# Moving the weight fold of the third block into the first, and reordering the start and end of the routed block

**Profiler page.** How to read it: one execution, slowest core, us unless ns; L and a number is a source line. 1 busy time by engine, 2 the same in 40 slices (tenths; PEclk the granted TensorE clock), 3 DMA queues, 4 the chain that set the end, 5 groups by cost and what they waited for, 6 DMA issues and landing times.

```text
span 254.4 us, 4334 instructions; the slowest of 8 cores (252.7 to 254.4 us)
## 1 busy us (share of the span) xinstructions
PE 230.2 (90%) x1535; PEld 190.4 (75%) x1535; DVE 170.3 (67%) x360; ACT 156.9 (62%) x307; POOL 134.9 (53%) x172
## 2 busy tenths in 40 slices
PE   7999999997899994989898999989999699999971
PEld 7888778886476663668576554668999699999970
DVE  3984593878678999777475332583548876777764
ACT  6559777227457884785247988745776167456521
POOL 5146393456139765568760545576546175586202
PEclk9999999999999998999999999999999999999998
DMA  6996000000000000005996000000007427330001
GB/s 169 335 326 233 1 3 0 0 3 0 3 3 0 1 0 0 1 3 129 303 340 221 0 0 3 1 3 0 1 3 249 135 115 243 116 138 3 1 0 41
DMA packets 3333, 19.88 MB, mean 78 GB/s; under 512 B 1008, under 2 KB 1264, under 8 KB 2032
## 3 DMA queue, kind: packets, MB, share of 16 engines
q1 hardware_dynamic: 3312, 19.61, 24.3%
HBM read 19.34 MB, written 0.26 MB: 77 GB/s over the span
## 4 chain that ended last, share of the span: by engine, by line
PE 61%; DVE 18%; ACT 8%; POOL 6%; issue 5%; POOLq 1%; DVEq 0%; ACTq 0%
PE ffn_bank L83 7%; PE ffn_bank L85 7%; PE ffn_bank L84 7%; PE attn_bank L83 5%; PE attn_bank L96 4%; PE attn_bank L85 4%; PE attn_bank L84 3%; PE ffn_bank L96 3%; PE attn_bank L1142 3%; PE attn_bank L1124 3%; POOL all_w_lo L324 2%; POOL ffn_h_lo L1302 2%; DVE ffn_square_up L1427 2%; DVE ffn_pair L490 2%; DVE ffn_h L521 1%
## 5 line engine op out<-in xcount | busy, mean ns | idle before, releaser
L85 PE MATMUL ffn_bank<-ffn_xT_hi,all_w_lo 128*128 128x256 f32 (+2 forms) x136 | 39.4, 290 | 0.0
L324 POOL TENSOR_TENSOR all_w_lo<-all_w,third_w_hi 128x512 fp32r<-128x512 f32 x16 | 22.4, 1433 | 14.9 <-ACT third_w_hi L320 14.9
L324 POOL TENSOR_TENSOR all_w_lo<-all_w,ffn_w_hi 128x512 fp32r<-128x512 f32 x16 | 22.0, 1408 | 13.3 <-ACT ffn_w_hi L320 13.3
L439 ACT ACTIVATE ffn_h_hi<-ffn_h 128x512 fp32r<-128x512 f32 x16 | 10.1, 632 | 28.2 <-DVE ffn_h L521 28.2
L85 PEld LDWEIGHTS ffn_bank<-ffn_xT_hi,all_w_lo 128*128 128x128 f32 (+1 forms) x136 | 25.4, 187 | 0.5
L1302 POOL TENSOR_TENSOR ffn_h_lo<-ffn_h,ffn_h_hi 128x512 fp32r<-128x512 f32 x14 | 18.6, 1330 | 10.3 <-ACT ffn_h_hi L1358 10.2
L83 PE MATMUL ffn_bank<-ffn_xT_hi,ffn_w_hi 128*128 128x256 f32 x64 | 18.4, 287 | 2.0 <-DVE ffn_h L521 2.0
L894 POOL TENSOR_TENSOR attn_at<-attn_at,attn_tri 128x256 f32<-128x256 f32 (+1 forms) x12 | 10.9, 917 | 17.4 <-ACT attn_at L953 17.4
L524 DVE TENSOR_TENSOR ffn_h_lo<-ffn_h,ffn_h_hi 128x512 fp32r<-128x512 f32 x16 | 11.7, 733 | 11.2 <-ACT ffn_h_hi L439 11.2
L83 PE MATMUL ffn_bank<-ffn_xT_hi,third_w_hi 128*128 128x256 f32 x64 | 18.3, 286 | 0.3 <-POOL all_w_lo L324 0.3
L84 PE MATMUL ffn_bank<-ffn_xT_lo,third_w_hi 128*128 128x256 f32 x64 | 18.1, 283 | 0.0
(11 more groups left out here) (376 smaller groups left out, 765.3 us busy)
## 6 DMA issues: line engine op xcount, KB each, us to landing
all_w<-w SPq DMA_DIRECT2D x8, 1536.0 KB, 8.9
all_w<-w SPq DMA_DIRECT2D x1, 3216.0 KB, 18.1
attn_staged<-w SPq DMA_DIRECT2D x3, 512.0 KB, 7.7
all_w<-w SPq DMA_DIRECT2D x1, 1024.0 KB, 20.0
all_x<-x SPq DMA_DIRECT2D x2, 256.0 KB, 3.6
attn_staged<-w SPq DMA_DIRECT2D x1, 280.0 KB, 5.2
out<-all_x SPq DMA_DIRECT2D x2, 128.0 KB, 1.7
all_carry<-carry SPq DMA_DIRECT2D x1, 0.5 KB, 8.6
```

The costliest lines, as they stand in the source:

```text
L85: return pe.matmul(out, w_lo, x_hi, start=False, stop=stop, skip_group_check=True)
L324: return eng.tensor_tensor(self.lo[:, at, cols], self.staged[:, at, cols], self.hi[e % len(self.hi)][:, cols], ALU.subtract)
```

**Old kernel.**

| | us |
|---|---|
| time before, median of 3 (lowest, highest) | 256.06 (255.84, 256.11) |
| the profiled execution's own time | 256.15 |
| its span on the slowest core | 254.4 |
| first block up to the routed block's first products, on this core | 0 to 67.1 |
| routed block, first expert-choice product to last output product | 67.1 to 115.2 |
| VectorE busy in 74 to 111 us (37 us) | 32.8 |
| TensorE busy in 74 to 111 us, its granted clock there | 31.2, 0.95 of full |

**Reference program.**

```python
# routed feed-forward block (16 experts, 8 chosen, inner width 64 -> 128 -> 64)
shared = x2 @ sw1.T * _sqrelu(x2 @ swg.T) @ sw2.T
xl = x2 @ Wdown.T
probas = jax.nn.sigmoid(x2 @ Wg.T)
_, idx = jax.lax.top_k(probas + biases, K)
p = jnp.take_along_axis(probas, idx, axis=-1)
p = p / p.sum(-1, keepdims=True) * SCALE
...
for e in range(E):
    ye = xl @ rw1[e].T * _sqrelu(xl @ rwg[e].T) @ rw2[e].T
    acc = acc + w_dense[:, e:e + 1] * ye
out = shared + acc @ Wup.T

# attention block: q and k go through a layernorm of each head after gamma and beta
def _feature_map(x, gamma, beta):
    return _layer_norm(x * gamma + beta)
```

**Change tried.** It does four things. The three parts of `fold` leave VectorE's routed loop and go into the first block: parts 0 and 1 behind `RA`, part 2 behind the last `M`; gamma and beta are loaded ahead of the attention weights, and the objects are made earlier for that. At the start of the routed block TensorE turns the expert probabilities between the two halves of the low-rank product, VectorE makes the choice before `xs`, and the token weights are turned and split one step earlier, without the four clock-keeping matmuls. The shared expert's output products move from the final loop to behind the down products of the items 14 and 15. One of six clock-keeping matmuls at the end goes.

```diff
 def routed_ffn(...):
-        FOLD_AT = (4, 7, 10)
-        @block.sync
-        def _(sp):
-            sp.wait_ge(prep.s_turned, 1)
-            folded.load(sp, gamma_dram, beta_dram)
@@ ScalarE
             for n in range(ITEMS2 + 2):
+                if n == 1:
+                    act.wait_ge(s_wTf, 1)
+                    act.activation(wT_hi[:, :], misc[0:2 * E2, :], ACT.Copy).then_inc(s_wThi, 1)
                 if n < ITEMS2:
...
-                if n == 1:
-                    act.wait_ge(s_wTf, 1)
-                    act.activation(wT_hi[:, :], misc[0:2 * E2, :], ACT.Copy).then_inc(s_wThi, 1)
@@ VectorE
-            dve.wait_ge(s_xhi, 1)
-            dve.scalar_tensor_tensor(xs[:, :], x_hi[:, :], keep_x[:, 0:1], xl_bank[:, :], ALU.mult, ALU.add)\
-               .then_inc(s_xs, 1)
...
             choose()
             weigh()
+            dve.wait_ge(s_xhi, 1)
+            dve.scalar_tensor_tensor(xs[:, :], x_hi[:, :], keep_x[:, 0:1], xl_bank[:, :], ALU.mult, ALU.add)\
+               .then_inc(s_xs, 1)
...
                     dve.engine_nop().then_inc(s_qu, 1)
+                    dve.wait_ge(s_wThi, 1)
+                    dve.wait_ge(s_const, 1)
+                    dve.scalar_tensor_tensor(ws[0:2 * E2, :], wT_hi[:, :], keep_w[:, 0:1], misc[0:2 * E2, :],
+                                             ALU.mult, ALU.add).then_inc(s_ws, 1)
                 else:
                     dve.tensor_tensor(qu[:, n % 2, :], q[:, n % 2, :], u_bank[n % 2][:, :], ALU.mult).then_inc(s_qu, 1)
-                    if n == 1:
-                        dve.wait_ge(s_wThi, 1)
-                        dve.wait_ge(s_const, 1)
-                        dve.scalar_tensor_tensor(ws[0:2 * E2, :], wT_hi[:, :], keep_w[:, 0:1], misc[0:2 * E2, :],
-                                                 ALU.mult, ALU.add).then_inc(s_ws, 1)
...
-                if n in FOLD_AT:
-                    folded.fold(dve, FOLD_AT.index(n))
@@ TensorE
-            for k in range(KH):
-                ins = both(xl_bank[:, :], "shrink", P, k, prep.hi[:, k, :], prep.lo[:, k, :], k == 0, k == KH - 1)
-            ins.then_inc(s_xl, 1)
+            both(xl_bank[:, :], "shrink", P, 0, prep.hi[:, 0, :], prep.lo[:, 0, :], True, False)
             pe.wait_ge(s_prT, 1)
             for t in range(NT):
                 ins = pe.transpose(misc[:, t * E2:(t + 1) * E2], probT[:, t * P:(t + 1) * P], ident[0:E2, 0:E2])
             ins.then_inc(s_pt, 1)
+            both(xl_bank[:, :], "shrink", P, 1, prep.hi[:, 1, :], prep.lo[:, 1, :], False, True).then_inc(s_xl, 1)
...
+            def shared_down(t):
+                wait_low(pe, "shared_down", 0, HID)
+                tok = slice(t * P, (t + 1) * P)
+                three_pass(pe, v_bank[t][:, 0:HID], s_hi[:, tok], s_lo[:, tok],
+                           wcol(w_hi, "shared_down", 0, HID), wcol(w_lo, "shared_down", 0, HID), True, False)
...
                     if n == 1:
+                        weights_turned()
                         pe.wait_ge(s_xs, 1)
...
-                    if n == 1:
-                        weights_turned()
-
                 if 2 <= n <= ITEMS2:
                     if n == 2:
-                        keep_clock(pe, acc_bank[:, :], w_hi[:, 0:512], 4)
                         pe.wait_ge(s_ws, 1)
...
+                    if m == E2 - 2:
+                        pe.wait_ge(*relu_done(ITEMS2 - 2))
+                        shared_down(1)
+                        pe.wait_ge(s_qu, ITEMS2 - 1)
+                        shared_down(3)
+                    if m == E2 - 1:
+                        pe.wait_ge(*relu_done(ITEMS2 - 1))
+                        shared_down(0)
+                        pe.wait_ge(s_qu, ITEMS2)
+                        shared_down(2)
-            keep_clock(pe, misc[:, :], w_hi[:, 0:512], 6)
+            keep_clock(pe, misc[:, :], w_hi[:, 0:512], 5)
...
             for t in range(NT):
...
-                three_pass(pe, out, s_hi[:, tok], s_lo[:, tok],
-                           wcol(w_hi, "shared_down", 0, HID), wcol(w_lo, "shared_down", 0, HID), True, False)
                 ins = three_pass(pe, out, a_hi[:, tok], a_lo[:, tok], wcol(w_hi, "grow", 0, HID),
                                  wcol(w_lo, "grow", 0, HID), False, True)
 def mamba(...):
             yield "RA", 0
+            yield "FOLD", 0
+            yield "FOLD", 1
             yield "EL", 0
...
             yield "M", 3
+            yield "FOLD", 2
             for t in range(NT):
                 yield "Y", t
...
+                if what == "FOLD":
+                    folded.fold(dve, t)
 def two_layers(...):
             sp.dma_start(w2[:, :], w2_dram).then_inc(w2_landed, 16)
+            folded.load(sp, gamma_dram, beta_dram)
             sp.dma_start(w3[:, :], w3_dram).then_inc(w3_landed, 16)
```

More of the change, by code:

```diff
@@ L630, with __init__ @@
     QK = WV // 512
-    def __init__(self, c, staged, lo, s_staged):
+    def __init__(self, c, staged, s_staged):
         self.staged, self.s_staged = staged, s_staged
-        self.hi, self.lo = c.sb("w3_hi", [P, W3], F32R), lo
         self.mean = c.sb("w3_mean", [P, KH * 2 * H3, 1])
@@ L640, in __init__, with split_into @@
         self.beta_row = c.sb("beta_row", [1, 2 * H3, D3])
+        self.s_land, self.s_step, self.s_hi = c.sem("gamma_landed"), c.sem("w3_step"), c.sem("w3_hi")
+    def split_into(self, c, lo):
+        self.hi, self.lo = c.sb("w3_hi", [P, W3], F32R), lo
         self.beta_hi, self.beta_lo = (c.sb(f"beta_{part}", [1, 2 * H3, D3], F32R) for part in ("hi", "lo"))
-    def signal_by(self, c):
-        self.s_land, self.s_step, self.s_hi = c.sem("gamma_landed"), c.sem("w3_step"), c.sem("w3_hi")
     def load(self, sp, gamma_dram, beta_dram):
@@ L1198, with routed_ffn @@
 LATE2 = 9
-def routed_ffn(nc, block, former, x, ident, half, entry, after, staged, w_hi, w_lo, down, route_const, folded, gamma_dram, beta_dram):
+def routed_ffn(nc, block, former, x, ident, half, entry, after, staged, w_hi, w_lo, down, route_const, folded):
     with ExitStack() as ctx:
@@ L1219, in routed_ffn @@
         LAG = 4
-        FOLD_AT = (4, 7, 10)
         RING = 5
-        folded.signal_by(c)
         sel, keep_x, keep_w = route_const.sel, route_const.keep_x, route_const.keep_w
@@ L1563, in mamba @@
 def mamba(nc, block, x, x_dram, ident, half, carry, carry_dram, after, w_dram, w2, w2_hi,
-          w2_lo, down, w2_landed, route_const, prefetch):
+          w2_lo, down, w2_landed, route_const, folded, prefetch):
     with ExitStack() as ctx:
@@ L2241, in prefetch_w2_w3 @@
             sp.dma_start(w2[:, :], w2_dram).then_inc(w2_landed, 16)
+            folded.load(sp, gamma_dram, beta_dram)
             sp.dma_start(w3[:, :], w3_dram).then_inc(w3_landed, 16)
             route_const.load(sp, bias2_dram)
+        folded = FoldedWeights(Core(nc, whole, "fold"), w3, w3_landed)
         former = mamba(nc, block, x, x_dram, ident, half, carry, carry_dram, two_in, w1_dram, w2, w2_hi, w2_lo,
-              down, w2_landed, route_const, prefetch_w2_w3)
+              down, w2_landed, route_const, folded, prefetch_w2_w3)
         third = Core(nc, whole, "third")
         experts = ExpertWeights(w4, w4_lo, third.sb("w4_hi", [P, W4], F32R), w4_landed, third.sb("router", [P, KH, E4]), third.sem("router_landed"))
-        folded = FoldedWeights(third, w3, w3_lo, w3_landed)
-        former = routed_ffn(nc, block, former, x, ident, half, two_in, three_in, w2, w2_hi, w2_lo, down, route_const, folded, gamma_dram, beta_dram)
+        folded.split_into(third, w3_lo)
+        former = routed_ffn(nc, block, former, x, ident, half, two_in, three_in, w2, w2_hi, w2_lo, down, route_const, folded)
         def prefetch_w4(sp):
```

**Outcome.** Change in run time: -0.59%.

| | before | after |
|---|---|---|
| time, us, median (lowest, highest) | 256.11 (255.84, 256.39) | 254.45 (254.07, 255.32) |
| ratio to before, 95% interval | | 0.9941 (0.992 to 0.9962) |
| the profiled execution's time; span of its slowest core | 256.15; 254.4 | 254.07; 252.3 |
| spans of all cores in it | 252.7 to 254.4 | 250.4 to 252.3 |

The kernel is faster by 1.7 us where 6.0 were forecast, and it lies above the range. Measured again on another chip, the same kernel took 255.18 us against 255.85, a ratio of 0.9973 (0.9953 to 0.9994): a gain there too, and a smaller one.

A forecast was written before the change was run, and what follows sets the result against it. TensorE was taken as the routed loop's limit where undisturbed, one item in 1.61 us. Terms -5.5 + 0.2 - 1.0 + 0.3 = -6.0 took 256.06 to 250.0 us, range 248.6 to 252.0.

The forecast's parts named there:

- allowed 0.4 us for the other engines: Routed loop: of 5.9 us hanging on the fold, 5.5 kept, since ScalarE and GpSimd will not follow perfectly.
- GpSimd's lower halves: Slower case, chance 0.03: folded weights land very late and these hold the dense routed loop; about 257 us.
- the loop starts 1 us earlier: Start of the routed loop: expert choice ahead of the low-rank input starts it about 1 us earlier; -1.0 us.
- 0.3 was charged: Shared output products between down products delay the last one about as much as they shorten the output; +0.3 us.
- The 0.2 charged: First stage: weights landing at about 25 us push VectorE about 0.8 us late, mostly into slack; +0.2 us.
- the gap of the first block: First stage: VectorE's second idle gap, 4.12 us before 42.37, fits the fold's third part, at most 3.9 us.

**Why the prediction was wrong.**

The forecast was 250.0 us, from -5.5 for taking the fold (VectorE's work on the attention weights, in three parts) out of the routed loop, +0.2 for its wait in the first block, -1.0 for an earlier start of the loop and +0.3 for the moved output products. Measured: 254.45.

**The main cause: the routed loop without the fold does not run at TensorE's pace.** The forecast said that TensorE is itself the limit where nothing disturbs it, at 1.61 us an item, 14.5 us for nine; it read this between two items behind a wait, and allowed 0.4 us for the other engines. Without the fold the nine items took 16.15 us on all eight cores. In fact a ring between ScalarE and VectorE sets 5.38 us for three items: VectorE's relu of every third item stands behind a product that waits for ScalarE's square, and ScalarE, whose next square needs that relu, then waits 0.89 us for it. The ring had been there before, and the first two of the fold's three parts ran largely in its slack: with one of them inside, three items took 5.56 and 5.64 us. With the fold moved alone, the last item's square came 2.3 us earlier than on a core of the kernel before whose clock had stayed full (34.99 us behind the first expert-choice product, 37.25 before); the three parts had cost 0.2, 0.25 and 1.8 us. With the relu put ahead of that product in the changed kernel, same work, three items took TensorE's 4.87 us, the last square came 2.85 us earlier than in the changed kernel, and the time was 252.0 us where three other variants on the same chip took 254.4 to 254.7. GpSimd's lower halves, which the forecast named as the danger, were the same there and did not hold the loop.

**The loop's gain was sized on the worst core.** The page shows the slowest core, and there the nine items from 7 to 16 took 20.36 us. On the four cores whose clock stayed full in the loop they took 17.65, and after the change 16.15 on all eight. Of the 2.7 us between them, 1.55 was TensorE at half clock behind the long wait, which struck four of the eight cores in this execution. The other 1.15 struck this core alone: a copy of the fold's third part took 1.53 us on it and 0.41 on the others, and TensorE waited 3.19 us in place of 2.05.

**The earlier start was given back to the ring.** Expert choice ahead of the low-rank input brought the first product of the token weights 1.1 us forward, as forecast, but the ring set the pace behind it: compared between two variants with and without the new start, only 0.1 us of it was left from item 3 on. The step "the loop starts 1 us earlier" held, the step from there to a gain did not.

**The moved output products cost more than forecast.** It was right that they stand between down products and delay the last one, but the term was mis-sized: at full clock the last down came 1.2 us later and the output behind it 0.45 us sooner, a loss of 0.75 us where 0.3 was charged. On two or three of the eight cores TensorE fell to half clock at the two waits ahead of them (0.69 and 0.93 us) and did part of that work at half speed: 4.3 to 4.5 us in place of 2.9. The half clock itself does not come from the move: with the products put back three cores had it too, and lost 1.1 to 1.2 us. With matmuls put into those waits, all eight cores kept the full clock and 2.9 us, in one execution. The Trainium skill, page "TensorE: Matmul & The Clock Gate", section "A second HAM failure mode: psum-queue depth-cycling", tells of a clock that swings between half and full when TensorE often stands idle for a moment between groups of matmuls. The trace agrees as far as one fall can: granted 0.88 and 0.84 of full in two stretches of 6 us on a core with the waits, 1.00 on all eight with them filled.

**The weights to be folded land later, and on each core at another time.** The forecast had them at 25 us, from an issue near 5; on the slowest core they were issued at 7.51, behind the loads of gamma and beta that the change puts ahead, and landed at 27.2. Over the cores the first part of the fold started between 25.3 and 28.5, in a variant as late as 30.1; the issues lie 1.2 us apart, so most of that spread is in the loads, and its cause stays open. On most cores the slack behind it took that up (56.1 us for the block, as before), on the latest it did not (56.7 after the change, 58.1 at most). The 0.2 charged is the mean of the eight, by luck, since it was reckoned from 25 us; and the time is the slowest core's. When they were loaded ahead of the routed block's weights, no core waited and the time was 0.6 us lower on the same chip (254.56, 255.18); how much of it came from the late cores was not shown.

**The sum.** On a core at full clock that gets its weights in time: -2.3 for the fold, -0.1 for the start, +0.75 for the output products, -1.6 in all from the first product to the attention block, as the best cores show (111.3 us before, 109.6 after). The slowest core of the profiled execution before and that of the one after differ by 2.1 us in their spans. From the first expert-choice product to the last square they gained 4.4 us, where 6.5 were forecast for the fold and the start: 2.4 that every core gained, 0.85 of half clock and 1.1 of the long copy that only the core before had. Behind the last square they lost 2.05 where 0.3 was charged: 0.7 for the moved products and 1.35 for the half clock, which the core after meets there. Over all executions the gain was 1.7 us and, on another chip, 0.7. There the mean span of a core fell by 1.4 us (253.36 to 251.94 over its runs), that of the slowest core of a run by 0.8 (254.26 to 253.49): part of what every core gains is lost again in the spread among them. Half clock and late weights struck some cores in both profiled executions of the changed kernel. How much of the difference between the two chips is due to that was not separated.

**What held.** The third part of the fold fitted the gap of the first block that it was given; it took 1.7 us there in place of 3.9.

**What to carry to other kernels.**

A pace read behind a wait is that of an engine catching up; take the pace over a whole period of the pattern, on the engine with the fewest gaps, and ask what ends its gap. Work that runs in the slack of a ring costs little where it stands, and an earlier start ahead of a ring is given back to it, so the ring is to be broken first. With eight cores, read the loop on all of them before pricing a stretch, since the slowest core has the accidents of one execution in it.

**What the runs showed of the hardware.**

The third part of the fold was quicker where GpSimd stood still: 1.7 us, against 3.95 on the slowest core of the kernel before and 2.8 on the others. In the routed loop, beside GpSimd's subtractions for the lower halves, its last two operations took, on VectorE of that slowest core:

```profile
95.39 1.25 DVE L672 SCALAR_TENSOR_TENSOR third_beta<-third_beta_mean,third_beta 128x16 f32<-128x16 f32 x1
96.67 1.53 DVE L674 COPY third_beta_row<-third_beta 1x512 f32<-1x512 f32 x1
```

In the first block, with GpSimd idle, the same two took 0.16 and 0.41 us:

```profile
40.80 0.16 DVE L671 SCALAR_TENSOR_TENSOR fold_beta<-fold_beta_mean,fold_beta 128x16 f32<-128x16 f32 x1
41.00 0.41 DVE L673 COPY fold_beta_row<-fold_beta 1x512 f32<-1x512 f32 x1
```

In the routed loop GpSimd ran two subtractions beside them, in 2.92 us on that core. On the seven other cores the first of the two operations took 1.24 to 1.25 us as well, but the copy 0.41 and the two subtractions 3.21 to 3.22: at the copy GpSimd was held up there, and VectorE here. The Trainium skill, page "SBUF — State Buffer", section "SBUF: two separate sides", says that VectorE and GpSimd have one pair of ports in common, and that where both want it (VectorE for an operation with two inputs in SBUF or in a two-port mode) whichever starts first holds it for the whole instruction. These rows agree with it; no run here isolated the port.
